# A vision layer with attention and soft experts: another order of the work in the tail, from the fifth pair of images on

### What is the reference?

```python
h = patchify(x) @ W + b                      # 16 x 64 x 192
h = concat([cls_tok, h], axis=1)             # 16 x 65 x 192
h = h + attention(layernorm(h))              # 12 heads, causal softmax
X = l2_normalize(layernorm(h))
logits = einsum('bmd,dnp->bmnp', X, l2_normalize(slot_params) * scale)
D = softmax(logits, axis=tokens)             # dispatch
C = softmax(logits, axis=slots)              # combine
X_tilde = einsum('bmd,bmnp->bnpd', X, D)     # slot inputs
H = gelu(einsum('bnpd,ndh->bnph', X_tilde, W_down) + b_down)
Y_tilde = einsum('bnph,nhd->bnpd', H, W_up) + b_up
out = h + einsum('bnpd,bmnp->bmd', Y_tilde, C)
```

### What was edited?

From the last turns of slot(t) on, the lists of all engines are put in a new order. The last pair gets buffers of its own (values, xn, dispatch weights, the turned weights, and banks for its logits, its turned weights and its slot inputs). Its dispatch weights, and what follows from them, go ahead of its combine weights, and some copies move from ScalarE to VectorE. The experts' hidden layer runs for eight images and then eight (before: twelve and four), the early half between the last pair's context and its turn. All eight token outputs have a bank each. The products for the class token go partly behind the token outputs. The filler of keep_clock is cut in other lengths.

```diff
-EARLY_IMAGES = B - 4
+EARLY_IMAGES = B // 2
...
-        v_pairs = sb("v_pairs", [128, 2, HP, VW])
+        v_pairs = [sb("v_pairs_0", [128, 2, HP, VW]), sb("v_pairs_1", [128, 2, HP, VW])]
...
-        hid_ps = s_ps[:, 0, :]
+        hid_bank = [s_ps[:, 0, :], q_ps]
         ys_bank = [s_ps[:, 1, :], s_ps[:, 2, :], s_ps[:, 1, :], s_ps[:, 2, :]]
-        y_bank = [t_ps, k_ps, q_ps]
+        y_bank = [o_ps, s_ps[:, 0, :], s_ps[:, 1, :], s_ps[:, 2, :], t_ps, k_ps, w_ps, q_ps]
         yc_ps = o_ps
+        spare, late_spare = s_ps[:, 2, :], s_ps[:, 0, :]
+        def logits_bank(p):
+            return o_ps if p == PAIRS - 2 else q_ps
...
+            norm2_powers(PAIRS - 2)
+            norm2_powers(PAIRS - 1)
+            relative(PAIRS - 2)
+            relative(PAIRS - 1)
...
+            def last_slot_logits():
+                pe.wait_ge(xnt_ready, PAIRS)
+                pe.wait_ge(dexp_ready, PAIRS - 2)
+                mm(q_ps[0:64, 0:129], ident_b[:, 0:64], slot_mask[:, :], start=True, stop=False)
+                two_chunks(q_ps[0:64, 0:129], lambda k: slot_dirs[:, k, :, :].rearrange("p b s -> p (b s)"),
+                           lambda k: xn_t[:, k, :], first=False).then_inc(slot_logits_done, 1)
+            def last_token_logits():
+                two_chunks(t_ps[:, 0:NS], lambda k: xn_t[:, k, 0:128], lambda k: slot_dirs[:, k, 0, :])\
+                    .then_inc(token_logits_done, 1)
+            def turn_last_disp():
+                pe.wait_ge(last_disp_ready, 1)
+                pe.wait_ge(h1_ready, PAIRS)
+                tr(k_ps[:, 0:128], last_disp[:, :], ident[:, :]).then_inc(disp_turned, 1)
+            def turn_last_comb():
+                pe.wait_ge(comb_ready, PAIRS)
+                pe.wait_ge(cexp_ready, PAIRS)
+                tr(t_ps[:, 0:128], comb[:, :, :, :].rearrange("p c b s -> p (c b s)"), ident[:, :]).then_inc(comb_turned, 1)
...
+            def last_slot_inputs():
+                pe.wait_ge(last_dispt_ready, 1)
+                pe.wait_ge(xrel_ready, PAIRS)
+                for kc in range(KC):
+                    last = mm(k_ps[0:DC, kc * 64:(kc + 1) * 64], xn_rel[(PAIRS - 1) % 2][:, kc * DC:(kc + 1) * DC],
+                              last_disp_t[:, :], start=True, stop=True)
+                last.then_inc(last_inputs_done, 1)
...
             queries_and_keys(PAIRS - 1)
-            turn_weights(PAIRS - 4)
             turn_probs(PAIRS - 2)
             values(PAIRS - 1)
             masks(PAIRS - 1)
             scores(PAIRS - 1)
             turn_norm2(PAIRS - 3, t_ps)
             context(PAIRS - 2, o_ps)
-            slot_inputs(PAIRS - 4)
+            turn_weights(PAIRS - 4)
             logits_by_token(PAIRS - 3)
             logits_by_slot(PAIRS - 3)
-            keep_clock(WAIT_SOFTMAX, t_ps)
+            slot_inputs(PAIRS - 4)
             turn_context(PAIRS - 2, o_ps)
             turn_probs(PAIRS - 1)
             projection(PAIRS - 2, o_ps)
             context(PAIRS - 1, k_ps)
+            hidden_units(range(0, EARLY_IMAGES))
+            keep_clock(WAIT_COPY, spare)
+            turn_context(PAIRS - 1, k_ps)
+            keep_clock(WAIT_COPY, spare)
+            projection(PAIRS - 1, k_ps)
             turn_weights(PAIRS - 3)
-            turn_context(PAIRS - 1, k_ps)
             turn_norm2(PAIRS - 2, t_ps)
             slot_inputs(PAIRS - 3)
-            projection(PAIRS - 1, k_ps)
+            keep_clock(WAIT_COPY, spare)
             logits_by_token(PAIRS - 2)
             logits_by_slot(PAIRS - 2)
-            pe.wait_ge(slots_ready, EARLY_IMAGES // 2)
-            hidden_units(range(0, EARLY_IMAGES))
-            keep_clock(WAIT_NORM2, o_ps)
+            slot_outputs(0)
+            keep_clock(WAIT_TURN, late_spare)
+            turn_norm2(PAIRS - 1, t_ps)
+            slot_outputs(1)
+            last_slot_logits()
+            last_token_logits()
+            keep_clock(WAIT_COPY, late_spare)
             turn_weights(PAIRS - 2)
-            keep_clock(WAIT_NORM2, o_ps)
-            turn_norm2(PAIRS - 1, t_ps)
-            keep_clock(WAIT_COPY, o_ps)
-            logits_by_token(PAIRS - 1)
-            logits_by_slot(PAIRS - 1)
+            turn_last_disp()
+            token_outputs(0)
+            token_outputs(1)
+            last_slot_inputs()
+            token_outputs(2)
+            token_outputs(3)
             slot_inputs(PAIRS - 2)
-            slot_outputs(0)
-            slot_outputs(1)
-            keep_clock(WAIT_COPY, o_ps)
-            turn_weights(PAIRS - 1)
+            cls_outputs(0)
+            turn_last_comb()
+            pe.wait_ge(last_slots_ready, 1)
+            keep_clock(WAIT_COPY, k_ps)
+            pe.wait_ge(slots_ready, PAIRS - 1)
+            hidden_units(range(EARLY_IMAGES, B))
+            cls_outputs(1)
+            keep_clock(WAIT_COPY, k_ps)
             slot_outputs(2)
-            token_outputs(0)
-            slot_inputs(PAIRS - 1)
-            token_outputs(1)
-            pe.wait_ge(slots_ready, PAIRS)
-            hidden_units(range(EARLY_IMAGES, B))
-            for p in range(2, EARLY_IMAGES // 2):
+            slot_outputs(3)
+            for p in range(4, 6):
                 token_outputs(p)
-            keep_clock(WAIT_COPY, o_ps)
-            slot_outputs(GROUPS - 1)
-            for c in range(GROUPS - 1):
-                cls_outputs(c)
-            token_outputs(PAIRS - 2)
-            token_outputs(PAIRS - 1)
-            cls_outputs(GROUPS - 1)
+            for p in range(6, PAIRS):
+                token_outputs(p)
+            cls_outputs(2)
+            cls_outputs(3)
...
-                routing_weights(t - 1)
+                if t < PAIRS - 3:
+                    routing_weights(t - 1)
+                else:
+                    largest_scores(t + 1)
                 if t == 1:
                     cls_rows()
+            def turned_late_probs(p):
+                dve.wait_ge(pt_done, 2 * p + 2)
+                dve.wait_ge(pv_done, p)
+                dve.tensor_copy(probs_t[:, 2:HP, :].rearrange("p i q -> p (i q)"), s_ps[:, 1, 0:4 * 128])\
+                   .then_inc(late_pt_ready, 1)
+            def last_slot_weights():
+                dve.wait_ge(last_dexp_ready, 1)
+                dve.reciprocal(last_d_inv[:, :], last_d_sum[:, :]).then_inc(last_dinv_ready, 1)
+                dve.wait_ge(last_dinv_ready, 1)
+                dve.tensor_scalar(last_disp[0:64, :], last_d_exp[:, 0:128], last_d_inv[:, 0:1], None, ALU.mult)\
+                   .then_inc(last_disp_ready, 1)
+            def last_token_weights():
+                dve.wait_ge(cexp_ready, PAIRS)
+                dve.reciprocal(c_inv[:, :], c_sum[:, :]).then_inc(cinv_ready, 1)
+                dve.wait_ge(cinv_ready, PAIRS)
+                dve.wait_ge(dc_done, PAIRS - 1)
+                dve.scalar_tensor_tensor(comb[:, (PAIRS - 1) % 2], c_exp[:, :].unsqueeze(1).to_broadcast([128, 2, NS]),
+                                         c_inv[:, 0:1], block_mask[:, :, :], ALU.mult, ALU.mult).then_inc(comb_ready, 1)
+            def turned_last_disp():
+                dve.wait_ge(disp_turned, 1)
+                dve.tensor_copy(last_disp_t[:, :], k_ps[:, 0:64]).then_inc(last_dispt_ready, 1)
+            def largest_last_slot_logits():
+                dve.wait_ge(slot_logits_done, 1)
+                dve.tensor_reduce(last_d_max[:, :], q_ps[0:64, 0:129], AX.X, ALU.max, negate=True)\
+                   .then_inc(last_dmax_ready, 1)
+            def largest_last_token_logits():
+                dve.wait_ge(token_logits_done, 1)
+                dve.wait_ge(cexp_ready, PAIRS - 1)
+                dve.tensor_reduce(c_max[:, :], t_ps[:, 0:NS], AX.X, ALU.max, negate=True).then_inc(cmax_ready, 1)
+            def slot_inputs(p):
+                dve.wait_ge(last_inputs_done, 1)
+                for kc in range(KC):
+                    last = dve.tensor_scalar(slots_t[:, kc, 2 * p:2 * p + 2, :].rearrange("d b s -> d (b s)"),
+                                             k_ps[0:DC, kc * 64:(kc + 1) * 64], cls_xn_t[:, kc, 0:1], None, ALU.add)
+                last.then_inc(last_slots_ready, 1)
...
-            largest_scores(PAIRS - 2)
             subtract_largest(PAIRS - 2, 0)
             subtract_largest(PAIRS - 2, 1)
             residual_and_mean(PAIRS - 3, o_ps)
             variance(PAIRS - 3)
+            routing_weights(PAIRS - 4)
+            turned_late_probs(PAIRS - 2)
             norm2(PAIRS - 3)
             largest_scores(PAIRS - 1)
             subtract_largest(PAIRS - 1, 0)
             subtract_largest(PAIRS - 1, 1)
             normalise_context(PAIRS - 2, o_ps)
             spread_values(PAIRS - 1)
+            turned_late_probs(PAIRS - 1)
             largest_logits(PAIRS - 3)
+            residual_and_mean(PAIRS - 2, o_ps)
+            normalise_context(PAIRS - 1, k_ps)
+            variance(PAIRS - 2)
             routing_weights(PAIRS - 3)
-            residual_and_mean(PAIRS - 2, o_ps)
```

(142 more changed lines are left out.)

23 lines of the change are left out of this document (12 added, 11 removed).

### Where does the old version spend its time?

How to read it: one execution, slowest core, us unless ns; L and a number is a source line. 1 busy time by engine, 2 the same in 40 slices (tenths; PEclk the granted TensorE clock), 3 DMA queues, 4 the chain that set the end, 5 groups by cost and what they waited for, 6 DMA issues and landing times.

```text
span 117.1 us, 3237 instructions
## 1 busy us (share of the span) xinstructions
PE 106.9 (91%) x1222; PEld 91.7 (78%) x1222; DVE 73.7 (63%) x269; ACT 52.2 (45%) x165; POOL 28.0 (24%) x65
## 2 busy tenths in 40 slices
PE   6977989998999899999999999999999399899891
PEld 4667778986997899899899989988688187786550
DVE  5305628689856974985697498579393807553512
ACT  2200541732654266357348437555456237774000
POOL 5702481055241043023204302400400222200000
PEclk9999999999999999999999999999999986999679
DMA  3998400040040004003100400000000000000222
GB/s 84 363 286 282 145 0 6 0 134 8 0 128 12 0 3 134 6 0 82 58 0 6 140 0 0 0 6 0 3 6 0 0 0 6 3 0 0 101 101 71
DMA packets 2751, 6.36 MB, mean 54 GB/s; under 512 B 320, under 2 KB 1104, under 8 KB 2736
## 3 DMA queue, kind: packets, MB, share of 16 engines
q1 hardware_dynamic: 2160, 5.47, 15.0%
q10 hardware_dynamic: 576, 0.69, 1.8%
HBM read 5.36 MB, written 0.80 MB: 53 GB/s over the span
## 4 chain that ended last, share of the span: by engine, by line
PE 56%; issue 18%; DVE 10%; DMA 7%; POOL 4%; ACT 2%; ACTq 1%; DVEq 0%; POOLq 0%
PE t_ps L449 10%; PE q_ps L374 10%; DMA pa<-pack_a 7%; PE k_ps L374 5%; PE o_ps L374 4%; PE k_ps L462 3%; PE s_ps L598 3%; PE s_ps L497 3%; PE o_ps L509 2%; PE o_ps L369 2%; PE s_ps L486 2%; POOL ln_s L323 2%; PE w_ps L374 2%; PE w_ps L556 2%; PE s_ps L473 1%
## 5 line engine op out<-in xcount | busy, mean ns | idle before, releaser
L323 POOL TENSOR_TENSOR ln_s<-ln_s,powers 128x2 f32<-128x2 f32 x8 | 5.7, 707 | 41.7 <-DVE ln_s L752 41.7
L449 PE MATMUL t_ps<-wt,xt_next 128*128 128x192 f32 x72 | 12.7, 326 | 0.0
L449 PEld LDWEIGHTS t_ps<-wt,xt_next 128*128 128x128 f32 x72 | 11.5, 190 | 0.0
L1078 ACT ACTIVATE probs<-s_sub 128x260 f32<-128x260 f32 (+1 forms) x16 | 8.3, 525 | 2.6 <-DVE s_sub L832 2.3
L323 POOL TENSOR_TENSOR ln_rstd<-ln_rstd,powers 128x1 f32<-128x1 f32 x8 | 4.4, 552 | 18.0 <-DVE ln_rstd L862 18.0
L1060 ACT ACTIVATE q_t<-q_ps 96x256 f32<-96x256 f32 x8 | 3.0, 380 | 12.7 <-PE q_ps L374 12.7
L832 DVE TENSOR_TENSOR s_sub<-s_ps,s_max 128x260 f32<-128x260 f32 (+1 forms) x16 | 8.6, 553 | 0.1
L826 DVE TENSOR_REDUCE s_max<-s_ps 128x12 f32<-128x780 f32 x8 | 7.8, 970 | 1.4 <-PE s_ps L486 1.3
L374 PE MATMUL q_ps<-ln_t,pb 96*96 96x128 f32 (+1 forms) x64 | 8.5, 274 | 0.0
L374 PE MATMUL k_ps<-ln_t,pb 96*96 96x128 f32 (+1 forms) x64 | 8.3, 271 | 0.0
L856 DVE TENSOR_TENSOR h_all<-t_ps,pa 128x192 f32<-128x192 f32 x7 | 2.5, 358 | 8.8 <-DMA pa<-pack_a 5.7
(11 more groups left out here) (199 smaller groups left out, 245.7 us busy)
## 6 DMA issues: line engine op xcount, KB each, us to landing
xt_next<-xt SPq DMA_DIRECT2D x7, 384.0 KB, 3.1
pc<-pack_c SPq DMA_DIRECT2D x1, 769.0 KB, 10.3
wt<-wtok SPq DMA_DIRECT2D x2, 288.0 KB, 4.0
out_tok<-h_all SPq DMA_DIRECT2D x2, 288.0 KB, 2.1
pb<-pack_b SPq DMA_DIRECT2D x1, 432.0 KB, 9.1
xt_first<-xt ACTq DMA_DIRECT2D x2, 192.0 KB, 4.3
pa<-pack_a ACTq DMA_DIRECT2D x1, 194.5 KB, 8.0
pd<-pack_d SPq DMA_DIRECT2D x1, 192.0 KB, 8.9
```

The source lines that it names most:

```text
L323: pool.tensor_tensor(dst, src, exponents, ALU.pow).then_inc(step, 1)
L449: last = mm(bank[:, 0:D], x[:, c, :], wt[:, c, :], start=c == 0, stop=c == PC - 1)
L1078: act.activation(probs[:, r].rearrange("p r m j -> p (r m j)"), s_sub[:, r].rearrange("p r h j -> p (r h j)"), ACT.Exp, scale=SM_SCALE)\
```

### How fast was the old version?

| | |
|---|---|
| time, median of 3 runs | 119.72 us (118.33 to 121.35) |
| the profiled execution: its time | 118.9 us |
| the profiled execution: its span | 117.1 us |
| granted TensorE clock over the span | 0.971 |
| TensorE (PE) busy | 106.9 us, 91% |
| VectorE (DVE) busy | 73.7 us, 63% |
| ScalarE (ACT) busy | 52.2 us, 45% |
| GpSimd (POOL) busy | 28.0 us, 24% |

### What was expected?

It took the last pair's chain, from context to slot inputs, then experts, token outputs and stores, as the bound. Terms of 0.9, 1.7, 0.7 and 1.3 sum to 4.6, cut to 4.2 off 119.7: 115.5 us, between 113.3 and 118.2.

### What happened to the run time?

New time over old: 0.943, so faster.

The changed kernel takes 111.75 us (median of 4 executions, 111.32 to 112.80), the kernel before in the same comparison 119.03. The ratio is 0.943, with a 95% interval of 0.9305 to 0.9555. The profiled execution has a span of 109.3 us (before: 117.1) at a mean granted clock of 1.0 (before: 0.971).

The account below looks back on a forecast made before the run.

Parts of the forecast that it names:

- The wait of VectorE for the last pair's context: Context leaves TensorE at 90.85 us, VectorE takes it at 92.15; pair 5's routing weights go behind it: 0.9 us off.
- The wait of the last pair's residual for pair 6's logits: Projection ends at 95.36 us, residual starts at 97.20; logits move behind it: 1.7 of 1.84 us should go.
- From the residual to the last slot inputs: 10.3 us on the last pair's chain; own buffers, dispatch weights first and copies on VectorE take 0.7 us off.
- the experts would wait for these: Part of the way to no gain: pair 6's slot inputs, now behind the last pair's, hold up the experts, 1.5 us.
- From the last slot inputs to the last residual: 7.3 us at the end of the chain; work added and work and bank waits removed, together 1.3 us off.
- four token outputs behind the experts: Behind the last slot inputs: counted as work the change adds, within the 1.3 us term; no size of its own.
- a low clock as a risk to the gain: Between last slot inputs and last residual: less than 1.3 us off if the clock falls again.
- The way to no gain: Larger late expert half at low clock costs 2 us more, experts wait 1.5 us for pair 6's slot inputs: 119 us.
- Steps that the prediction put at nothing: No gain counted before the context leaves TensorE (90.85 us), nor from VectorE's take-up to the projection's end.
- The discount: Sum of 4.6 us cut to 4.2 for waits that the new order makes.

### Why was the prediction wrong: right in direction, 3.75 us short?

- **Main cause.** Most of the gain is the new tail itself, the order of the last pair's chain on all engines at once with the buffers that allow it, and not the clock. With filler products alone put into the kernel before, the clock stayed at 1.0 and it took 116.78 us; the changed kernel takes 111.75, also at 1.0. That leaves 5.0 us for order, buffers, expert split and the other lengths of filler together. The other part, 2.2 us of medians (119.03 to 116.78; 1.8 us in the trace, 1.4 by the ratio), is TensorE's clock, which before lay at half for 3.1 and 3.4 us in the tail. One swap shows the order's weight: with the last pair's residual put back behind the spread of the early hidden units and pair 6's logits, and TensorE's wait filled so that the clock held, the changed kernel took 114.16 us, 2.4 us more.

- **The wait of VectorE for the last pair's context, counted at 0.9 us, was right:** the context leaves TensorE and VectorE takes it 0.18 us later instead of 1.30, so 1.1 us.

- **The wait of the last pair's residual for pair 6's logits, counted at 1.7 us, was right in the total:** 1.84 us became 0.03. But 0.5 us of it were not VectorE's order, they were logits computed at half the clock: with filler alone it was 1.33 us. And the step alone brings far less. Swapped by itself in the kernel before, it gave 118.81 against 119.03 us, and 0.2 to 0.8 us less when executions of like clock are compared. In its trace the second norm stood behind pair 6's routing weights on VectorE and eight filler products on TensorE, but the clock was at half there, so the share of each is not shown.

- **From the residual to the last slot inputs, counted at 0.7 us, was right in the sum, in part by luck:** 10.29 became 9.60 us. The last pair's own steps became 1.74 us shorter (8.55 us), more than twice the count, and pair 6's slot inputs, ready 1.05 us behind them, take the rest back. The prediction feared that the experts would wait for these. They didn't: the inputs were ready at 101.72 us, and the late hidden units started at 102.22, behind TensorE's turn of the combine weights and four filler products.

- **The step that failed: from the last slot inputs to the last residual, counted at 1.3 us, was mis-sized.** 7.32 became 5.15 us, 2.2 us less. Filler alone brings 1.3 us of these, since token outputs, filler and the last expert output ran at half the clock. The new order, split and banks bring the other 0.8, though the late half of the experts is twice as large. The prediction took four token outputs behind the experts as added work, but the kernel before has six behind its last slot inputs (pairs 2 to 7), and the changed one four (pairs 4 to 7); no run took that part alone. It took a low clock as a risk to the gain; its removal was a large part of it. The way to no gain, the larger late half at a low clock, did not happen: the clock was 1.0 in all four executions.

- **Steps that the prediction put at nothing.** It began at the end of the last pair's context. That point itself came 0.75 us sooner, counted from the last embedding, and the stretch from the context's take-up to the end of its projection shrank from 3.21 to 2.67 us, since the projection no longer stands behind pair 6's turn and pair 5's slot inputs. I lay the 0.75 us to the earlier exponentials, the probabilities copied by two engines at once, and eight filler products (1.05 us on TensorE) that are gone from the stretch ahead; no run took any of these alone.

- **The discount.** The six terms measured are 0.75, 1.12, 0.54, 1.81, 0.69 and 2.17 us, 7.1 in sum, against 4.6 forecast. Taking 0.4 off for waits to come had no row behind it. The rest of the miss is the start: the median before was 119.03 us in the comparison and not 119.7.

- **What stays open.** How the 5.0 us divide between ScalarE's order, the last pair's own buffers, the split of the experts and the filler. The changed kernel has 26 filler products fewer in its tail than the kernel before with filler alone, and leaving out its own last 26 made it another 1.0 to 1.8 us quicker where the clock held. VectorE's and TensorE's order without ScalarE's brought only 1.0 us over filler alone in the trace, and not clear of noise. There the last pair's exponentials waited for a table load of 1.28 us and the copies behind it, and the reciprocal of the sums behind an expert bias on VectorE.

The profile's table loads agree with one figure of the Trainium skill and not with another. The page "ScalarE: Activation LUTs", section "What ACT_TABLE_LOAD costs", gives about 1283 ns for the load and 2.66 us for a switch with its drain. Here the load takes 1.28 us, and in the kernel before it starts 0.02 us behind ScalarE's last instruction (98.08 to 98.10) and is followed by the next at 99.39, so a switch cost 1.3 us. The measurement decides.

### What carries over to other kernels?

Where several engines run fixed lists, find the item of the last batch that ends last, and follow it through every list: moving it ahead on one engine gained nothing clear of noise here (0.2 to 0.8 us at like clock), on two 1.0 us in the trace, and with all of them, own buffers, another expert split and other filler 5.0 us. Read the granted clock by stretch before sizing a stage, because rows at half the clock are no measure of the stage, and an exposed wait on TensorE can cost twice: 2.4 us of order became up to 7.4 us when the clock fell behind it; the same order with the wait filled separates the two.

### What did the runs show of the hardware that was not expected?

- TensorE's clock fell behind waits of the kernel's own making: in the kernel before it fell at 95.5 us, 2.5 us behind a stretch with 0.46 us of work in 2.2 us, and with the last pair's residual late at about 100.8 us, 1.1 us behind one with 0.12 in 2.3 us. In every stretch read in windows it was about 0.5 or 1.00 apart from windows that hold a change. The Trainium skill, page "TensorE: Matmul & The Clock Gate", section "Part 1: The HAM clock gate", says that the gate's ratio is only half or full, and the traces agree.
- It is not the same in every execution. Without the tail's filler one program gave mean clocks of 1.0, 1.0, 0.970 and 0.912, and 109.93 to 118.09 us.
- Once low it can stay low: for 20 us in that program, though PE was busy in 19.90 of 20.40 us, for 9.8 us with 9.52 busy in the kernel before with one step of VectorE moved, and for 3 us in the kernel before. No run shows what ends it.
- Filler is not free. At the full clock the changed kernel without its 26 tail products took 109.93 and 110.78 us, with them 111.75.
